# Gate and up by seven block products instead of eight, with the ternary weights made by ScalarE and VectorE together

## The edit

Two neighbouring blocks of 128 features, two neighbouring windows of 512 tokens and the two halves of the 2048 inputs make a 2 x 2 by 2 x 2 block product. The new kernel computes such a quad with seven products of 8 matmuls each, for gate and for up, in place of eight. The seven left sides are blocks or sums of blocks of the ternary weights (`Wp`, made by `combine`), the seven right sides are blocks or sums of blocks of the tokens (`tokens`, made once by `token_sum`, ten sums of 128 x 4096 bf16). Products are accumulated in three pairs of PSUM banks; partial results that two outputs need are kept in `Ta`. There are 64 quads of four outputs each. A weight job is now: ScalarE multiplies by the inverse mean and adds a rounding constant, VectorE clips, ScalarE takes the constant off and writes fp8. Four jobs come ahead of the first matmul. The host lays the gate and up weights out in blocks, and the sign of the scale `g_swn` is turned, so the down block has one factor of -1 less. The functions and loops that make this up:

```diff
+        xs = [[place(f"xs{p}{k}", 65536 + 24576 * p + 8192 * k, [128, 4096], BF16) for k in range(3)] for p in range(2)]
+        Wp = [[place(f"wp{m}{e}", 114688 + 14336 * e + 7168 * m, [128, 7 * 1024], FP8) for e in range(2)] for m in range(2)]
...
+        PROD = [(5, "B11", "c"), (6, "B22", "d"), (4, "s1", "a"), (3, "s4", "c"), (0, "s3", "d"), (2, "s7", "c"),
+                (1, "s6", "d")]
+        COMB = [(5, 1, 3, ALU.add), (6, 0, 2, ALU.add), (4, 0, 3, ALU.add), (2, 2, 3, ALU.subtract),
+                (1, 1, 0, ALU.subtract)]
...
+                for b, (at, name, bk) in enumerate(PROD):
+                    for m in range(2):
+                        ready(i, b, m)
+                        W, x = Wp[m][i // 2 % 2], tokens(i % 2, name)
+                        for ic in range(8):
+                            mm = T.matmul(bank(i, m, bk), W[:, 1024 * at + 128 * ic:1024 * at + 128 * (ic + 1)],
+                                          x[:, 512 * ic:512 * (ic + 1)], start=(b < 3 and ic == 0), stop=(ic == 7),
+                                          skip_group_check=(b >= 3))
+                        mm.then_inc(t_m, 1)
...
+                A.activation(Ta[m][:], bank(i, m, "c"), AF.Identity).then_inc(a_cp, 1)
...
+                A.activation(wfb[j % 3][:], wfb[j % 3][:], AF.Identity, bias=g_rnd, scale=g_inv[:, m:m + 1]).then_inc(a_rnd, 1)
...
+                A.activation(dst, wfb[j % 3][:], AF.Identity, bias=g_nrnd, saturate=False).then_inc(a_tern, 1)
...
+            for i in range(NQ):
+                jobs = jobs_of(i)
+                if i:
+                    silu(i - 1, 3)
+                copy(i, 0)
+                if i:
+                    magnitude(i - 1, 2)
+                copy(i, 1)
+                if i:
+                    magnitude(i - 1, 3)
+                for j in jobs[0:2]:
+                    rounding(j)
+                for j in jobs[0:1]:
+                    ternary(j)
+                silu(i, 0)
+                for j in jobs[1:2]:
+                    ternary(j)
+                magnitude(i, 0)
+                silu(i, 1)
+                for j in jobs[2:3]:
+                    rounding(j)
+                magnitude(i, 1)
+                silu(i, 2)
+                for j in jobs[2:3]:
+                    ternary(j)
...
+                V.tensor_scalar(wfb[j % 3][:], wfb[j % 3][:], RND - 1.0, RND + 1.0, ALU.max, ALU.min).then_inc(v_clip, 1)
...
+                V.tensor_tensor(to, one, two, op, saturate=False).then_inc(v_cmb, 1)
...
+                V.tensor_tensor(Ta[m][:], bank(i, m, "d"), Ta[m][:], ALU.add).then_inc(v_s, 1)
...
+            def token_sum(p, part):
+                dst, x, y, op = [("s1", "B11", "B22", ALU.add), ("s7", "s4", "B22", ALU.add),
+                                 ("s4", "s4", "B11", ALU.subtract), ("s6", "B11", "s3", ALU.add),
+                                 ("s3", "s3", "B22", ALU.subtract)][part]
+                if part in (2, 4):
+                    V.wait_ge(v_xs, 5 * p + part)
+                V.tensor_tensor(tokens(p, dst), tokens(p, x), tokens(p, y), op).then_inc(v_xs, 1)
...
+                V.tensor_tensor(Ta[m][:], bank(i, m, "a"), Ta[m][:], ALU.subtract).then_inc(v_p, 1)
...
+            def gate_out(i, n):
+                o, w = 4 * i + n, 2 * (i % 2) + KIND[n][1]
+                V.wait_ge(t_m, 14 * i + (7 if n == 0 else 9))
+                if o >= 3:
+                    V.wait_ge(v_max, o - 2)
+                V.tensor_tensor(sg[o % 3][:], bank(i, 0, "cd"[n]), Cg[:, w * 512:(w + 1) * 512],
+                                ALU.mult).then_inc(v_p, 1)
+            def up_out(i, n):
+                o = 4 * i + n
+                V.wait_ge(t_m, 14 * i + (8 if n == 0 else 10))
+                V.wait_ge(a_silu, o + 1)
+                if i:
+                    V.wait_ge(m_h[n], 16 * i)
+                    V.wait_ge(a_abs, 4 * (i - 1) + n + 1)
+                V.tensor_tensor(hb[n][:], bank(i, 1, "cd"[n]), sg[o % 3][:], ALU.mult).then_inc(v_p, 1)
+            def last_out(i, n, m):
+                o = 4 * i + n
+                V.wait_ge(t_m, 14 * i + (11 if n == 2 else 13) + m)
+                V.wait_ge(v_p, 10 * i + 1 + m)
+                if m == 0:
+                    if o >= 3:
+                        V.wait_ge(v_max, o - 2)
+                    dst = sg[o % 3][:]
+                else:
+                    if i:
+                        V.wait_ge(m_h[n], 16 * i)
+                        V.wait_ge(a_abs, 4 * (i - 1) + n + 1)
+                    dst = hb[n][:]
+                V.tensor_tensor(dst, bank(i, m, "cd"[n - 2]), Ta[m][:], ALU.add).then_inc(v_p, 1)
+            def gate_scale(i, n):
+                o, w = 4 * i + n, 2 * (i % 2) + KIND[n][1]
+                V.wait_ge(v_p, 10 * i + (7 if n == 2 else 9))
+                V.tensor_tensor(sg[o % 3][:], sg[o % 3][:], Cg[:, w * 512:(w + 1) * 512], ALU.mult).then_inc(v_tg, 1)
+            def product(i, n):
+                o = 4 * i + n
+                V.wait_ge(a_silu, o + 1)
+                V.wait_ge(v_p, 10 * i + (8 if n == 2 else 10))
+                V.tensor_tensor(hb[n][:], hb[n][:], sg[o % 3][:], ALU.mult).then_inc(v_h, 1)
...
             V.wait_ge(v_cg, NW)
+            for j in range(4):
+                clip(j)
+            for k in range(5):
+                combine(0, 0, k)
+                combine(0, 1, k)
+                token_sum(0, k)
+            for i in range(NQ):
+                jobs, q = jobs_of(i), i // 2 + 1
+                more = q < NQ // 2
                 if i:
+                    product(i - 1, 3)
+                if i:
+                    row_max(i - 1, 2)
+                if more and i % 2:
+                    for k in range(2, 5):
+                        combine(q, 0, k)
+                if i:
+                    row_max(i - 1, 3)
+                rest_sum(i, 0)
+                rest_sum(i, 1)
+                for j in jobs[0:1]:
+                    clip(j)
+                left(i, 0)
+                for j in jobs[1:2]:
+                    clip(j)
+                left(i, 1)
+                if i == 0:
+                    token_sum(1, 0)
+                    token_sum(1, 1)
+                gate_out(i, 0)
+                if more and i % 2:
+                    combine(q, 1, 0)
+                up_out(i, 0)
+                if more and i % 2:
+                    combine(q, 1, 1)
+                gate_out(i, 1)
+                row_max(i, 0)
+                up_out(i, 1)
+                if more and i % 2:
+                    combine(q, 1, 2)
+                for j in jobs[2:3]:
+                    clip(j)
+                if i == 0:
+                    token_sum(1, 2)
+                last_out(i, 2, 0)
+                gate_scale(i, 2)
+                if more and i % 2:
+                    combine(q, 1, 3)
+                row_max(i, 1)
+                last_out(i, 2, 1)
+                if more and i % 2:
+                    combine(q, 1, 4)
+                if i == 0:
+                    token_sum(1, 3)
+                    token_sum(1, 4)
+                product(i, 2)
+                last_out(i, 3, 0)
+                gate_scale(i, 3)
+                last_out(i, 3, 1)
+                if more and i % 2 == 0:
+                    combine(q, 0, 0)
+                    combine(q, 0, 1)
+            product(NQ - 1, 3)
+            row_max(NQ - 1, 2)
...
+    def blocks(name):
+        w = vec(name).reshape(DF // 256, 2, 128, 2, 8, 128)
+        return np.ascontiguousarray(w.transpose(0, 3, 5, 1, 4, 2)).reshape(DF, D)
```

More of the change, by code:

```diff
@@ L78, in build @@
     d_bob = din("bob", [128, D])
-    d_wg = din("wgT", [D, DF])
-    d_wu = din("wuT", [D, DF])
+    d_wg = din("wgB", [DF, D])
+    d_wu = din("wuB", [DF, D])
     d_wd = din("wdT", [DF, D])
@@ L111, in build @@
     g_negB = const("g_negB", 1600, [128, NH], F32)
-    g_mean = const("g_mean", 1664, [128, 9], F32)
-    g_swn, g_tau, g_ntau = g_mean[:, 0:3], g_mean[:, 3:6], g_mean[:, 6:9]
+    g_mean = const("g_mean", 1664, [128, 16], F32)
+    g_swn, g_inv, g_rnd, g_nrnd = g_mean[:, 0:3], g_mean[:, 3:6], g_mean[:, 6:7], g_mean[:, 7:8]
     g_rec127 = const("g_rec127", 1728, [128, 1], F32)
@@ L211, in build @@
     LASTU = [max(u for u in range(NU) if (UNITS[u][0], UNITS[u][2]) == g) + 1 for g in GROUPS]
-    wsum = [(0, d_wg, t, c) for t in range(D // 128) for c in range(DF // 2048)]
-    wsum += [(1, d_wu, t, c) for t in range(D // 128) for c in range(DF // 2048)]
-    wsum += [(2, d_wd, t, 0) for t in range(DF // 128)]
+    wsum = [(wd, t) for wd in (d_wg, d_wu, d_wd) for t in range(DF // 128)]
     NWA = NU // 2
     def wa_src(k):
-        _, wd, ti, c = wsum[k]
-        return wd.ap()[ti * 128:(ti + 1) * 128, c * 2048:(c + 1) * 2048]
+        wd, ti = wsum[k]
+        return wd.ap()[ti * 128:(ti + 1) * 128, :]
     def column(u):
@@ L948, in _ @@
             own.settle()
-            own.step(V.tensor_scalar(g_swn, tot[:], -1.0, None, ALU.mult))
```

(267 more changed lines are left out.)

8 lines of the change are left out of this document (5 added, 3 removed).

## The program it belongs to

```python
def _weight_quant(w):
    scale = jnp.clip(jnp.mean(jnp.abs(w)), EPS, None)
    wq = jnp.clip(jnp.round(w / scale), -1.0, 1.0) * scale
    return w + jax.lax.stop_gradient(wq - w)

def _act_quant(x):
    scale = 127.0 / jnp.clip(jnp.max(jnp.abs(x), axis=-1, keepdims=True), EPS, None)
    xq = jnp.clip(jnp.round(x * scale), -128.0, 127.0) / scale
    return x + jax.lax.stop_gradient(xq - x)

def _bitlinear(x, w):
    return jnp.einsum('...i,oi->...o', _act_quant(x), _weight_quant(w))
...
gate = _bitlinear(x, w_gate)      # w_gate: 8192 x 2048
up = _bitlinear(x, w_up)          # w_up:   8192 x 2048
return _bitlinear(jax.nn.silu(gate) * up, w_down)
```

## Where the time went without the edit

| what | us |
|---|---|
| two runs of the kernel | 5086.33 and 5500.27, median 5293.3 |
| the profiled execution's own time | 5089.62 |
| its span, slowest core | 5088.1 |
| TensorE matmul busy | 4863.9 (96%) |
| VectorE busy | 2871.4 (56%) |
| ScalarE busy | 1658.7 (33%) |
| mean granted TensorE clock, the cores | 0.980 to 0.982 |

### Its profile

How to read it: one execution, slowest core, us unless ns; L and a number is a source line. 1 busy time by engine, 2 the same in 40 slices (tenths; PEclk the granted TensorE clock), 3 DMA queues, 4 the chain that set the end, 5 groups by cost and what they waited for, 6 DMA issues and landing times. The chain is left out here.

```text
span 5088.1 us, 68555 instructions; the slowest of 8 cores (5074.1 to 5088.1 us)
## 1 busy us (share of the span) xinstructions
PE 4863.9 (96%) x23314; PEld 2236.6 (44%) x23314; DVE 2871.4 (56%) x3518; ACT 1658.7 (33%) x2011; POOL 376.3 (7%) x398
## 2 busy tenths in 40 slices
PE   6999999998899999895999999999999978999999
PEld 3444444443444444442444444444444433444444
DVE  4644566665677767557766666666666554223210
ACT  3410466665788888461111111111111100000000
POOL 1121222222000000230000000000000000000000
PEclk9999999999999999997999999999999989999999
DMA  7541667777855555346656555555556345555533
GB/s 184 164 88 39 172 197 196 200 196 204 222 188 187 195 183 174 133 141 178 189 168 164 146 162 164 169 166 168 154 148 167 100 140 196 199 185 184 200 135 105
DMA packets 355092, 845.73 MB, mean 166 GB/s; under 512 B 94016, under 2 KB 159936, under 8 KB 303296
## 3 DMA queue, kind: packets, MB, share of 16 engines
q1 hardware_dynamic: 314864, 757.41, 47.2%
q0 software_dynamic: 21456, 50.38, 5.5%
q10 hardware_dynamic: 18432, 33.56, 2.3%
HBM read 715.44 MB, written 159.38 MB: 172 GB/s over the span
## 5 line engine op out<-in xcount | busy, mean ns | idle before, releaser
L1082 PE MATMUL ps<-ctxT,wgt 128*128 128x512 bf16 x4096 | 927.4, 380 | 33.6 <-DVE wut L1123 33.6
L1089 PE MATMUL ps<-ctxT,wut 128*128 128x512 bf16 x4096 | 925.9, 379 | 0.0
L1257 PE MATMUL ps<-wds,hq 128*128 128x512 fp8e4 x4096 | 888.6, 381 | 36.0 <-DMA wds<-wdtd 29.4
L492 PE MATMUL ps<-xT,wh 128*128 128x512 bf16 x3072 | 697.5, 381 | 0.0
L668 ACT ACTIVATE E<-ps,g_negB 128x1024 bf16<-128x1024 f32 (+3 forms) x640 | 615.4, 985 | 146.5 <-PE ps L511 141.6
L1257 PEld LDWEIGHTS ps<-wds,hq 128*128 128x128 bf16 x4096 | 400.9, 98 | 523.6 <-issue 42.5
L1082 PEld LDWEIGHTS ps<-ctxT,wgt 128*128 128x128 fp8e4 x4096 | 400.4, 98 | 518.7 <-issue 35.8
L1089 PEld LDWEIGHTS ps<-ctxT,wut 128*128 128x128 fp8e4 x4096 | 400.1, 98 | 484.0
L475 PE MATMUL ps<-wv,xT 128*128 128x512 bf16 x2048 | 451.9, 382 | 3.1 <-DMA wv<-WvT 3.1
L531 PE MATMUL ps<-E,vb 128*128 128x512 bf16 (+3 forms) x1280 | 436.4, 349 | 15.5 <-DVE E L866 7.7
L492 PEld LDWEIGHTS ps<-xT,wh 128*128 128x128 bf16 x3072 | 295.0, 98 | 341.0 <-issue 10.0
(11 more groups left out here) (135 smaller groups left out, 4033.6 us busy)
## 6 DMA issues: line engine op xcount, KB each, us to landing
wa_t<-wgT SPq DMA_DIRECT2D x64, 1024.0 KB, 6.1
wt<-wdT SPq DMA_DIRECT2D x64, 1024.0 KB, 5.3
wf<-wgT SPq DMA_DIRECT2D x64, 1024.0 KB, 6.7
wf<-wuT SPq DMA_DIRECT2D x64, 1024.0 KB, 5.8
wf<-wdT SPq DMA_DIRECT2D x64, 1024.0 KB, 4.9
hd<-hb SPq DMA_DIRECT2D x256, 256.0 KB, 2.8
hst<-hd SPq DMA_DIRECT2D x64, 1024.0 KB, 5.5
wds<-wdtd SPq DMA_DIRECT2D x128, 512.0 KB, 4.4
```

The lines of the kernel that those rows point to most:

```text
L492: mm = T.matmul(pb[2 + u % 4], wh[g % 3][:, ic * 128:(ic + 1) * 128], xT[:, at:at + 512], start=(ic == 0), stop=(ic == NIC - 1))
L1082: mm = T.matmul(pb[i % 4], wgt[fw % 2][:, at:at + 128], ctxT[:, (w * NIC + ic) * 512:(w * NIC + ic + 1) * 512], start=(ic == 0), stop=(ic ...
L1089: mm = T.matmul(pb[4 + i % 4], wut[fw % 2][:, at:at + 128], ctxT[:, (w * NIC + ic) * 512:(w * NIC + ic + 1) * 512], start=(ic == 0), stop= ...
L1257: mm = T.matmul(pb[base + tb], hq[w % 2][:, f * 512 + tb * 128:f * 512 + (tb + 1) * 128], wds[n % 3][:, c8 * 512:(c8 + 1) * 512], start=(f ...
```

## On the chip

New time over old: 0.9642, so faster.

| | kernel before | changed kernel |
|---|---|---|
| profiled execution | 5089.62 us | 4898.24 us |
| its span, slowest core | 5088.1 us | 4896.6 us |
| lowest of all executions | 5086.33 us | 4894.85 us |
| median of all executions | 5341.66 us (10) | 4971.78 us (11) |
| TensorE matmul busy | 4863.9 us (96%) | 4630.6 us (95%) |

The time went to 0.9642 of that before, 95% interval 0.9596 to 0.9688: 3.6% faster. The medians of all executions also hold ones in which the cores of a die had a clearly lower granted clock and took longer; the ratio leaves those out.

A forecast was written before the change was run, and what follows sets the result against it. TensorE was taken to bound the gate and up block: 5089 us, less 221 for the dropped eighth of matmuls, plus 20 for small waits and 30 for the start, gives 4918 us, 8 times in 10 between 4870 and 5020.

The forecast's parts named there:

- The sign: Whole kernel: faster by over 2% at 0.78, within 2% at 0.12, slower at 0.10.
- the mechanism for the body of the block: Gate and up block: TensorE bounds it; seven products for eight take away an eighth of 1769 us, 221 us.
- the term for the start: Block start: fewer weight jobs, but weight sums (11 us) and token sums (23 us) before VectorE's first PSUM reading; 30 us charged.
- TensorE stays the limit: Gate and up quads of 24.2 us: VectorE at 21.7 us and ScalarE at 21.4 us at most keep up.
- The bad case that the prediction named: Gate and up quads: VectorE becomes the limit, 29.9 us a quad, kernel about 5260 us; slower overall given 0.10.
- The small waits: Gate and up quads: TensorE waits a little for other engines, charged 0.3 us a quad, 20 us.

## Afterwards

### Why the prediction was right or wrong

The prediction said 4918 us, from 5089 - 221 + 20 + 30, in a range of 4870 to 5020 us, and the profiled execution took 4898.24 us against 5089.62 us before. The sign held, and so did the mechanism for the body of the block; the term for the start was mis-sized.

The main cause of the gain is that TensorE, which set the pace of the gate and up block, has 7168 matmuls there instead of 8192. When the last product was done twice, so that the old number of matmuls came back and all else stayed changed, the kernel took 5086.67 us, 0.9998 of the time before. At the old pace (a gate and an up output of 16 matmuls each in 6.91 us) an eighth of the block's 1769.6 us is 221 us, and 191.5 us of it are left in the spans, 5088.1 against 4896.6 us.

"TensorE stays the limit" held, and it was close. VectorE was foreseen at 21.7 us of a 24.2 us quad, 90%. (A quad is four outputs made by 112 matmuls.) It was busy 89.5 us of a 100 us stretch. With seven products but the ternary weights made by VectorE in two passes, the kernel took 5293.21 us: in such a stretch VectorE was busy 94.5% and TensorE only 83%. The other way round, the new ternary pass put into the kernel before without the seven products took 5092.35 us, no gain. So the second part of the change brings no time of its own, and without it the first part would have cost 204 us. The bad case that the prediction named, VectorE as the limit at about 5260 us, did not come about: it needed a clip at 2.29 us on f32 output, and the clip took 1.224 us. The two passes on VectorE brought the same limit by another way. The Trainium skill, "VectorE: DVE Perf Modes", section "Mode 2×_2P — use both read ports for one tensor", says that a `tensor_scalar` in SBUF gets two results a cycle even in f32, while a `tensor_tensor` cannot; the trace agrees, with 1224 ns against 2291 ns for 2048 elements.

The small waits were charged at 0.3 us a quad, 20 us. They show as 20.2 us of idle time and cost 23.4 us by the length of the quads. That this is so close is luck, for the 0.3 us was not worked out from anything. The waits come once in a pair of quads, behind the one that holds eight of the pair's ten weight sums. Without the weight sums from the third pair on, TensorE waited for VectorE nowhere after 2500 us and the kernel took 4874.79 us. An even spread of the sums was not tried.

The step that failed is the start, charged at "30 us over the old 33.6 us". It came to 8.7 us over: the first wait is 17.5 us shorter (16.1 against 33.6 us, four weight jobs instead of twelve), and the first three quads together take 26.2 us more than three without a wait (42.56, 30.77 and 25.38 us against 24.17 us each). Two things were mis-sized. The sums of tokens were priced by the row of an f32 sum, twice 2.29 us for 4096 elements; on bf16 they took 2.28 us each, so ten of them cost 22.8 us and not 46 us:

```profile
L1274 DVE TENSOR_TENSOR xs<-ctxT 128x4096 bf16<-128x4096 bf16 x6 | 13.6, 2282 | 0.0
...
L1274 DVE TENSOR_TENSOR ctxT<-ctxT 128x4096 bf16<-128x4096 bf16 x4 | 9.1, 2286 | 0.1
```

And the saved first wait was not counted on its own. How much of the 21.3 us (30 less 8.7) comes from each was not tried apart. TensorE's slower run in the first two quads, at a granted clock of 0.88 and 0.94, was not foreseen either, and works the other way. The same page of the Trainium skill, section "Mode 2×_1P — pack two bf16 into one 32-bit read", gives `tensor_tensor` two results a cycle on packed 16-bit data; the trace agrees, with 4096 bf16 elements in the time of 2048 f32 ones.

### What to carry to other kernels

When one engine is full and the others are not, a form of the computation with fewer of its instructions can pay nearly by their count (here 191.5 of 221 us), but only as far as the engine that takes over the extra sums still fits into the shorter period. Price that engine per period, and look at the fullest period and not at the mean alone: here 90% on the mean, with eight of ten sums in every second quad, cost 23 us, and taking the sums away gave it back. Price each added pass by a row of its own type: the sums of tokens took half of what the f32 row said. A lighter load on an engine that is not the limit brings nothing alone (5092.35 us), yet it can be what makes another change possible (4898.24 instead of 5293.21 us).

### What the runs showed of the hardware

- VectorE sums of two tensors in SBUF cost by their type: 1218 ns for 1024 fp8 elements, 2291 ns for 2048 f32, 2282 ns for 4096 bf16 (elements of one partition). So of these three fp8 has about the pace of f32, and bf16 has twice that.
- ScalarE took 2082 ns for 2048 f32 elements with a scale and a bias from SBUF. With one operand from SBUF it took 1992 ns where it wrote fp8 (the second pass of a weight job) and 2003 ns where it wrote f32 (the scaling in the second norm), so here fp8 output costs nothing extra.
- Where VectorE was the limit (seven products, ternary weights by two VectorE passes), short waits also slowed the matmuls behind them. After a wait of 5.26 us, 32 matmuls took 9.10 us instead of 7.07; the granted clock was 0.50 from 3227.7 to 3234.4 us, the lower of its two levels (1.2 and 2.4 GHz), and 0.93 on the mean of that 100 us stretch. In the changed kernel, with waits of 0.58 us once in a pair of quads, it stayed at 1.00.
- At the full clock 32 matmuls of 512 columns take 6.90 us, 215.6 ns each, while all eight cores do the same (a quad without a wait took 24.17 us on each of them). The Trainium skill, "TensorE: Matmul & The Clock Gate", section "Wait — 56ns, not 53.3ns?", gives 215.7 ns start to start for them; the trace agrees.
